# An audio-tower kernel on one core: two output buffers in turn, and tiles moved by DMA laid on even lines

## The chip, the cores and the metric

The kernel runs on one NeuronCore of one Trainium2 chip. The metric is the device time of one execution in microseconds (us). The kernel before takes 646.61 us, the median of three runs (645.93 to 646.90). A core has five engines that run their own instruction streams and meet through semaphores: PE (TensorE, matmuls, with weight loads shown as PEld), DVE (VectorE), ACT (ScalarE), POOL (GpSimd) and SP (SyncE, which here only issues DMAs).

## The reference, cut to what matters

The input `x` holds 128 sequences of 375 steps with 64 features. Three state-space layers follow each other, and after each of the first two, neighbouring steps are averaged in pairs (372, 186, then 93 steps are used). Attention over the 93 steps and a mixture of six experts come behind.

```python
for i in range(3):                       # state-space layers
    dbc = x @ W_dbc[i].T                 # 1 + 64 + 64 columns
    delta = softplus(dt * W_dt[i] + b_dt[i])
    h = scan(exp(delta * -exp(A_log[i])), delta * x * B)
    x = (h * C).sum(-1) + D[i] * x
    if i < 2: x = mean of neighbouring steps of x
h = x + attention(layernorm(x))          # 8 heads, second-order features, 93 steps
h = h + experts(layernorm(h))            # router, 6 experts, two of them chosen
return h                                 # (128, 93, 64)
```

## The kernel before, in words

The 128 sequences are worked in 16 groups of 8. A group passes six units: A and B (layer 0, four sequences each: 128 partitions by 744 columns), C (layer 1, all eight sequences, 744 columns), D (layer 2, 372 columns), `att` and `ffn`. Two features-by-sequence halves share the 128 partitions: 64 partitions hold the features of one sequence, 64 those of another.

The order of the work is written out by hand. `ORDER` holds for each engine one text of entries such as `ffn.out:11` (unit, step, group), and `walk` runs through it. So every engine issues its steps in a fixed order, up to five groups interleaved. `need(g, step, back=k)` makes the engine wait until that step of group g-k is done; it waits on a counting semaphore of the engine that does the step, and DMAs have semaphores of their own. Nothing is skipped or reordered at run time: a step that waits holds back all that stands behind it on its engine.

The tiles that the change touches:

- `x_A`, `x_B`, `x_C` (`[128, 3, 372]`, float32) and `x_D` (`[128, 3, 186]`) hold a unit's input. Rows 0 and 1 are written by ACT (L967, from the transposed input) or by POOL (L887, step `pooled`, the pairwise sums of the layer before). Row 2 is a copy of row 1 with the two halves of the partitions exchanged. Step `swap` on SP makes it with two DMAs of 64 partitions each (L759). Step `z` on PE (L1267) and `du` on POOL (L872) read row 2.
- `xin_A` and `xin_B` take the input from HBM, four DMAs a group (L711), in pieces of 256 bytes.
- `osb` (`[93, 8, 64]`, 2,048 bytes a partition) is the output of a group. ACT writes it in step `ffn.out` (L1113) from PSUM, and SP stores it in step `ffn.store` (L763), 744 pieces of 256 bytes. There is one such buffer, so `ffn.out` of group g waits for the store of group g-1. The last group is stored in two halves, one by SP and one by ACT (L1117).
- `decay`, `y_rec`, `attT`, `fin` and the three `hidw` tiles are filled by DMA once at the start (some as views under other names) and hold intermediate results later.

The kernel allocates tiles one behind another in each partition, and their starts fall on multiples of 32 bytes. Counted by their sizes, and with the first tile at byte 16,512 of the partition (a multiple of 64) in the program as built, `decay`, `xin_A`, `xin_B`, all four `x` tiles, `y_rec`, `attT`, `hidw0` and `hidw2` start 32 bytes past a multiple of 64; `fin`, `hidw1` and `osb` start at a multiple of 64. Row 2 of `x_A`, `x_B` and `x_C` lies 2,976 bytes behind the tile's start, so it starts at a multiple of 64, and row 1 starts 48 bytes past one. Row 2 of `x_D` lies 1,488 bytes behind, 48 bytes past a multiple of 64, and row 1 of it starts 8 bytes past one. `osb` starts 64 bytes past a multiple of 256. The four `pm` tiles, which no DMA touches, start in turn at a multiple of 64 and 32 bytes past one.

The part of `ORDER` around the one wait on the output buffer reads as follows. On ACT: `... rqk:14, pm31:13, pm30:13, ffn.out:11, lnorm:14, hid1_0:12, yT3:13, rnorm:14, v1:14, nln:13 ...` (the entries named by a step alone are those of `att` and `ffn`). On PE: `... ffn.gT:12, att.v:14, att.nrow:13, att.nq:14 ...`. On SP: `... C.swap:15, D.swap:15, ffn.store:10, ffn.store:11, ...`.

Of the kernel before, what the change touches and what calls it, by code (L numbers as in the profile page):

```python
# [16 lines left out]

# [3 lines left out]
ALU = mybir.AluOpType  # L21
# [6 lines left out]
P = 128  # L28
# [8 lines left out]
def audio_tower(nc, x, A_log, Dp, W_dbc, W_dt, b_dt, Wqkv, bqkv, Wproj, bproj, temperature,  # L37
# [23 lines left out]
    ctx = ExitStack()  # L61
    with ctx:
        def sb(name, shape, dt=F32):
            return ctx.enter_context(nc.sbuf_tensor(name, shape, dt))

        sems = {}
# [50 lines left out]
        least = sb("least", [P, 4])  # L117
        decay = sb("decay", [P, LAYERS, NS])
        decay_max = sb("decay_max", [P, LAYERS])
# [30 lines left out]

        xin = {u: sb(f"xin_{u}", [XP, 2, XJ, 2, E]) for u in "AB"}
        xs = {u: sb(f"x_{u}", [P, 3, WIDE[u]]) for u in UNITS}
        soft = per_unit("soft")
# [32 lines left out]
        yT = sb("yT", [P, NPAIR, 2 * TOUT])  # L186
        y_rec = sb("y_rec", [P, 2 * TOUT])
        attT = sb("attT", [P, NPAIR, 2, TOUT])
        rh = sb("rh", [P, COLS])
# [8 lines left out]
        gateT = sb("gateT", [P, COLS], BF16)  # L198
        fin = sb("fin", [P, COLS])
        hid1 = sb("hid1", [P, 2, COLS])  # L200
        hid2 = sb("hid2", [P, 2, COLS])
        hidw = [sb(f"hidw{k}", [P, 2, COLS]) for k in range(NEP)]

# [9 lines left out]
        b3_to = attT[0:NX, 3].rearrange("p a n -> p (a n)")[:, 16:16 + P]  # L213
        osb = sb("osb", [TOUT, GB, E])
        flag_f = sb("flag_f", [1, 1])
# [398 lines left out]
        for g_ in range(2 * NG):  # L614
            COUNT["sp A.load", g_] = COUNT["sp B.load", g_] = 64 * (g_ + 1)
            COUNT["sp ffn.store", g_] = 16 * (g_ + 1)
            for u_ in UNITS:
                COUNT[f"sp {u_}.swap", g_] = 32 * (g_ + 1)
        done = {who: sem(f"{who.replace(' ', '_').replace('.', '_')}_done") for who in
                ("pe", "act", "dve", "pool", "sp A.load", "sp B.load", *(f"sp {u}.swap" for u in UNITS), "sp ffn.store")}  # L620

# [30 lines left out]
        def out_of(job, g):  # L652

            return ring[:, BANK[job, g]:BANK[job, g] + JOBS[job][0]]
# [47 lines left out]
        def _(sp):  # L702
# [46 lines left out]
            def do(g, u, s):  # L749
                if u == "prep":  # L750
                    prepare(s)
                if s == "load" and g > 0:
                    need(g, f"pe {u}.xT", back=1)
                    load_x(u, g % NG * GB)
                if s == "swap":
                    need(g, *x_ready(u))
                    need(g, f"pe {u}.z", f"pool {u}.du", f"dve {u}.based", back=1)
                    for r in (0, E):
                        sp.dma_start(xs[u][E - r:2 * E - r, 2, :], xs[u][r:r + E, 1, :]).then_inc(done[f"sp {u}.swap"], 16)  # L759
                if s == "store":  # L760
                    need(g, "act ffn.out")
                    n_out = GB // 2 if g == NG - 1 else GB
                    sp.dma_start(out[bass.ds(g % NG * GB, n_out), :, :].rearrange("b t e -> t b e"),  # L763
                                 osb[:, 0:n_out]).then_inc(done["sp ffn.store"], 16)

# [4 lines left out]
            with sp.If(again != 0):  # L770
                sp.wait_ge(done["sp ffn.store"], 16 * NG)
                sp.wait_ge(sem("last_store"), 16)
                walk(GENERAL["sp"], do, lambda: None)
                sp.wait_ge(done["sp ffn.store"], 32 * NG)
            sp.wait_ge(done["sp ffn.store"], 16 * NG)
            sp.wait_ge(sem("last_store"), 16)
# [3 lines left out]
        def _(pool):  # L780
# [78 lines left out]
            def ssm(g_, u, s):  # L859
# [20 lines left out]
                if s == "pooled":  # L880
                    need(g_, f"pool {u}.y")
                    to = "D" if u == "C" else "C"
                    need(g_, *x_read(to), back=1)
                    pairs = base[u][:].rearrange("p (t two) -> p t two", two=2)
                    to_cols = xs[to][:, 0:2].rearrange("p b c -> p (b c)")
                    at = COLS if u == "B" else 0
                    g.tensor_tensor(to_cols[:, at:at + COLS], pairs[:, :, 0], pairs[:, :, 1], ALU.add).then_inc(me, 1)  # L887

# [50 lines left out]
        def _(act):  # L939
# [126 lines left out]
            def experts(g, u, s):  # L1066
# [41 lines left out]
                if s == "out":  # L1108
                    need(g, "pe ffn.oT")
                    need(g, "sp ffn.store", back=1)  # L1110
                    if g == NG:
                        act.wait_ge(sem("last_store"), 16)
                    a.activation(osb[:].rearrange("t b e -> t (b e)"), out_of("ffn.oT", g)[0:TOUT, 0, :],  # L1113
                                 ACT.Copy).then_inc(me, 1)
                    if g == NG - 1:
                        act.wait_ge(me, COUNT["act ffn.out", g])
                        act.dma_start(out[g * GB + GB // 2:(g + 1) * GB, :, :].rearrange("b t e -> t b e"),  # L1117
                                      osb[:, GB // 2:GB]).then_inc(sem("last_store"), 16)

# [767 lines left out]
```

## Time and profile before

| | |
|---|---|
| median of 3 runs | 646.61 us (645.93 to 646.90) |
| profiled execution, its own time | 645.23 us |
| span of that execution, first to last instruction | 643.5 us |
| instructions | 22,845 |
| PE busy | 567.3 us, 88% of the span |
| DVE busy | 526.0 us, 82% |
| ACT busy | 513.3 us, 80% |
| POOL busy | 436.6 us, 68% |
| DMA | 28.51 MB in 77,574 packets |

The span leaves out 1.7 us of the profiled execution's own time. That execution is 1.4 us faster than the median. An engine's busy time counts only its compute instructions, not waits or the issuing of DMAs. [...] In the chain of work that ended last, each piece is what released the next, so its sum is the span. A DMA's time to landing runs from its issue until its semaphore has its full count.

### The profile page before, as it was taken

The numbers are of one execution on the slowest core, as the hardware profiler recorded it, in microseconds if no ns is written. First come the engines' busy times: TensorE is split into PE (matmuls) and PEld (weight loads), VectorE is DVE, ScalarE is ACT, GpSimd is POOL, SyncE is SP. The second block draws the span as 40 slices with busy tenths as digits, with TensorE's granted clock in tenths as the row PEclk, the third lists the DMA queues.
The fourth block names the chain that finished last, engine by engine and source line by source line (L and its number), as shares of the span: only waits on it lengthen the run. The fifth ranks groups of instructions, "written<-read, shape, count | busy, mean of one in ns | idle before, by whom it ended". The sixth has DMA issues, their size and how long they took to land.

```text
span 643.5 us, 22845 instructions
## 1 busy us (share of the span) xinstructions
PE 567.3 (88%) x9531; PEld 297.8 (46%) x9531; DVE 526.0 (82%) x924; ACT 513.3 (80%) x1044; POOL 436.6 (68%) x597
## 2 busy tenths in 40 slices
PE   2666777899999999999899999999999999989993
PEld 1232323555454545555454455555555544545441
DVE  5898899999979898988888888989898887654342
ACT  1334558889988999999888897999989887878781
POOL 7747799888777877876776777688785866423120
PEclk9986579999999999999999999999999999999997
DMA  3432232132121222122021222131310100000001
GB/s 73 80 83 52 61 69 63 41 66 53 38 56 26 62 59 51 32 57 57 21 63 42 61 45 61 38 68 31 66 23 21 27 20 14 21 14 8 9 13 29
DMA packets 77574, 28.51 MB, mean 44 GB/s; under 512 B 69271, under 2 KB 77463, under 8 KB 77463
## 3 DMA queue, kind: packets, MB, share of 16 engines
q1 hardware_dynamic: 71290, 25.92, 18.7%
q10 hardware_dynamic: 6173, 1.05, 1.0%
q8 instruction: 77, 1.26, 0.8%
q14 instruction: 34, 0.28, 0.1%
HBM read 13.25 MB, written 3.05 MB: 25 GB/s over the span
## 4 chain that ended last, share of the span: by engine, by line
PE 53%; DVE 16%; ACT 15%; POOL 5%; DMA 4%; issue 4%; ACTq 2%; SPq 2%; DVEq 0%; POOLq 0%
PE ring L1267 8%; PE ring L1346 5%; PE ring L1359 5%; PE ring L1454 4%; PE ring L1253 4%; PE ring L1425 3%; PE ring L1434 3%; ACT pm L1050 2%; DVE ring L1716 2%; PE ring L1242 2%; PE ring L1336 2%; PE ring L1222 2%; PE ring L1405 2%; PE ring L1329 1%; DMA x_D<-x_D 1%
## 5 line engine op out<-in xcount | busy, mean ns | idle before, releaser
L1050 ACT ACTIVATE pm<-ring 93x744 f32<-93x744 f32 x128 | 96.3, 782 | 10.8 <-PE ring L1346 9.9
L1346 PE MATMUL ring<-q_exp,qk 32*93 32x372 f32 x512 | 56.2, 507 | 7.5 <-POOL q_exp L894 1.0
L1844 DVE TENSOR_TENSOR hidw<-hid,ring 128x744 f32<-128x744 f32 x48 | 44.3, 923 | 17.8 <-PE ring L1415 13.2
L1359 PE MATMUL ring<-pm,v 97*32 97x93 f32 x2048 | 53.5, 245 | 1.3 <-DVE base_A L1720 0.6
L1093 ACT ACTIVATE hid<-ring,b_col 128x372 f32<-128x372 f32 x96 | 49.4, 568 | 4.2 <-PE ring L1434 3.2
L894 POOL TENSOR_TENSOR q_exp<-qk,mask_q 128x1488 f32<-128x1488 f32 x16 | 43.0, 2685 | 10.1 <-DVE qk L1774 10.1
L1359 PEld LDWEIGHTS ring<-pm,v 97*32 97x32 f32 x2048 | 41.7, 109 | 16.0 <-ACT pm L1050 3.0
L1100 ACT ACTIVATE hid<-ring,b_col 128x744 f32<-128x744 f32 x48 | 42.2, 879 | 7.8 <-PE ring L1425 5.5
L879 POOL TENSOR_TENSOR base_C<-base_C,carry_C 128x744 f32<-128x744 f32 x16 | 28.4, 1777 | 27.0 <-DVE carry_C L1725 19.0
L1425 PE MATMUL ring<-hid,w 64*64 64x372 f32 x384 | 40.2, 488 | 0.6 <-ACT rows_hi_D L974 0.2
L1434 PE MATMUL ring<-nrm_f,w 64*64 64x372 f32 x384 | 39.5, 485 | 0.0
L872 POOL TENSOR_TENSOR du_B<-delta_B,x_B 128x744 f32<-128x744 f32 x16 | 28.6, 1786 | 12.0 <-ACT delta_B L991 11.0
L879 POOL TENSOR_TENSOR base_A<-base_A,carry_A 128x744 f32<-128x744 f32 x16 | 28.3, 1771 | 11.4 <-DVE carry_A L1725 11.4
L1454 PE MATMUL ring<-hidw,w 128*64 128x372 f32 x192 | 34.8, 500 | 0.0
L872 POOL TENSOR_TENSOR du_C<-delta_C,x_C 128x744 f32<-128x744 f32 x16 | 28.8, 1797 | 7.0 <-ACT delta_C L991 7.0
L872 POOL TENSOR_TENSOR du_A<-delta_A,x_A 128x744 f32<-128x744 f32 x16 | 28.7, 1793 | 3.2 <-ACT delta_A L991 2.7
L1346 PEld LDWEIGHTS ring<-q_exp,qk 32*93 32x93 f32 x512 | 17.0, 154 | 27.5 <-POOL q_exp L894 2.9
L879 POOL TENSOR_TENSOR base_B<-base_B,carry_B 128x744 f32<-128x744 f32 x16 | 28.5, 1780 | 0.0
L1712 DVE TENSOR_TENSOR_SCAN carry_B<-dec_B,ring 128x744 f32<-128x744 f32 x16 | 27.2, 1699 | 0.4
L903 POOL TENSOR_SCALAR oh<-logit 93x48 f32<-93x48 f32 x16 | 5.5, 341 | 32.3 <-DVE logit L1812 21.0
L1712 DVE TENSOR_TENSOR_SCAN carry_A<-dec_A,ring 128x744 f32<-128x744 f32 x16 | 27.2, 1698 | 0.2
L1712 DVE TENSOR_TENSOR_SCAN carry_C<-dec_C,ring 128x744 f32<-128x744 f32 x16 | 27.1, 1695 | 0.2
(366 smaller groups left out, 1753.4 us busy)
## 6 DMA issues: line engine op xcount, KB each, us to landing
xin_A<-in_x_dram SPq DMA_DIRECT2D x62, 93.0 KB
xin_B<-in_x_dram SPq DMA_DIRECT2D x62, 93.0 KB
x_A<-x_A SPq DMA_DIRECT2D x32, 93.0 KB, 3.0
x_B<-x_B SPq DMA_DIRECT2D x32, 93.0 KB, 3.0
x_C<-x_C SPq DMA_DIRECT2D x32, 93.0 KB, 2.2
out_dram<-osb SPq DMA_DIRECT2D x15, 186.0 KB
x_D<-x_D SPq DMA_DIRECT2D x32, 46.5 KB, 1.9
w<-in_L_ffn_expert_w_dram SPq DMA_DIRECT2D x6, 48.0 KB
```

Of the source, the lines that this page charges most:

```text
L872: g.tensor_tensor(halves(du[u][:]), halves(delta[u][:]), xs[u][:, 0::2, :], ALU.mult).then_inc(me, 1)
L879: g.tensor_tensor(base[u][:], base[u][:], carry[u][:], ALU.add).then_inc(me, 1)
L1050: a.activation(pm[q % 2][h][0:TOUT].rearrange("m a j n -> m a (j n)"), out_of(f"att.s{q}{h}", g)[0:TOUT, :, 0:COLS], ACT.Square, bias=2.0, ...
L1093: ins = a.activation(hid1[:, h], out_of(f"ffn.h1_{k}", g)[:, h, 0:COLS], ACT.Relu, bias=b1_col[:, h, k:k + 1])
L1267: ins = mm(o[to:to + E, b, 0:wide], w[r:r + E, r:r + E], src[r:r + E, b, :], start=True, stop=True, tile_position=(r, to))
L1346: ins = mm(o[h][0:TOUT, b, 0:COLS], qk[r:r + 32, 1, q * TOUT:(q + 1) * TOUT], q_exp[r:r + 32, q].rearrange("p j n -> p (j n)"), start=True ...
L1359: ins = mm(o[32 * j:32 * j + 32, 0, h * TOUT:h * TOUT + TOUT], rows[:, at:at + 32], pm[q % 2][h][:, b, j, :], start=(b == 0), stop=(b == 1 ...
L1425: ins = mm(o[to:to + E, h, 0:COLS], w2[r:r + E, k, h], hid1[r:r + E, h], start=True, stop=True, tile_position=(r, to))
L1434: ins = mm(o[E * i:E * i + E, h, 0:COLS], w1[E * h:E * h + E, 2 * k + i], hn[E * h:E * h + E, :], start=True, stop=True, tile_position=(E ...
L1454: ins = mm(o[E * h:E * h + E, 0, 0:COLS], w3[:, k], hidw[k][:, h], start=False, stop=True, skip_group_check=True, tile_position=(0, E * h))
L1712: v.tensor_tensor_scan(carry[u][:], dec[u][:], b_made(u, g), 0.0, ALU.mult, ALU.add).then_inc(me, 1)
L1844: tt(hidw[k][:], hid2[:], out_of(f"ffn.g_{k}", g)[:, :, 0:COLS], ALU.mult).then_inc(me, 1)
```

## The change

It has four parts. `osb` becomes two buffers used in turn by the group's parity, each with a store semaphore of its own, and `ffn.out` now waits for the store of group g-2. A helper `lined` counts the bytes laid so far, each tile rounded up to 32, and puts a gap tile of 32 bytes ahead of a tile that would start off a multiple of 64; `decay`, `xin`, `x`, `y_rec`, `attT`, `fin`, `hidw` and `osb` are made with it. The rows of the `x` tiles grow from 1,488 to 1,536 bytes (from 744 to 768 for `x_D`), and all users see the first 372 (186) columns of each. Because rows 0 and 1 are no longer one contiguous run, `pooled` writes row 0 or row 1 of `x_C` by name for A and B, and both rows of `x_D` through a three-dimensional pattern for C. At its end SP waits on two store semaphores and not one.

```diff
+        LINE, GRAIN = 64, 32
+        laid = [0]
+
         def sb(name, shape, dt=F32):
+            laid[0] += -(-prod(shape[1:]) * {F32: 4, BF16: 2, I32: 4}[dt] // GRAIN) * GRAIN
             return ctx.enter_context(nc.sbuf_tensor(name, shape, dt))
+
+        def lined(name, shape, dt=F32):
+
+            if laid[0] % LINE:
+                sb(f"{name}_gap", [P, GRAIN // 4])
+            return sb(name, shape, dt)
...
-        decay = sb("decay", [P, LAYERS, NS])
+        decay = lined("decay", [P, LAYERS, NS])
...
-        xin = {u: sb(f"xin_{u}", [XP, 2, XJ, 2, E]) for u in "AB"}
-        xs = {u: sb(f"x_{u}", [P, 3, WIDE[u]]) for u in UNITS}
+        xin = {u: lined(f"xin_{u}", [XP, 2, XJ, 2, E]) for u in "AB"}
+        xs = {u: lined(f"x_{u}", [P, 3, -(-WIDE[u] // 16) * 16])[:, :, 0:WIDE[u]] for u in UNITS}
...
-        osb = sb("osb", [TOUT, GB, E])
+        osb = [lined(f"osb{i}", [TOUT, GB, E]) for i in range(2)]
...
-            COUNT["sp ffn.store", g_] = 16 * (g_ + 1)
+            COUNT[f"sp ffn.store{g_ % len(osb)}", g_] = 16 * (g_ // len(osb) + 1)
...
                     sp.dma_start(out[bass.ds(g % NG * GB, n_out), :, :].rearrange("b t e -> t b e"),
-                                 osb[:, 0:n_out]).then_inc(done["sp ffn.store"], 16)
+                                 osb[g % len(osb)][:, 0:n_out]).then_inc(done[f"sp ffn.store{g % len(osb)}"], 16)
...
-            sp.wait_ge(done["sp ffn.store"], 16 * NG)
+            for i in range(len(osb)):
+                sp.wait_ge(done[f"sp ffn.store{i}"], 16 * NG // len(osb))
...
-                    pairs = base[u][:].rearrange("p (t two) -> p t two", two=2)
-                    to_cols = xs[to][:, 0:2].rearrange("p b c -> p (b c)")
-                    at = COLS if u == "B" else 0
-                    g.tensor_tensor(to_cols[:, at:at + COLS], pairs[:, :, 0], pairs[:, :, 1], ALU.add).then_inc(me, 1)
+                    if u == "C":
+                        to_cols, pairs = xs[to][:, 0:2], base[u][:].rearrange("p (b t two) -> p b t two", b=2, two=2)
+                        g.tensor_tensor(to_cols, pairs[:, :, :, 0], pairs[:, :, :, 1], ALU.add).then_inc(me, 1)
+                    else:
+                        to_cols, pairs = xs[to][:, "AB".index(u)], base[u][:].rearrange("p (t two) -> p t two", two=2)
+                        g.tensor_tensor(to_cols, pairs[:, :, 0], pairs[:, :, 1], ALU.add).then_inc(me, 1)
...
                     need(g, "pe ffn.oT")
-                    need(g, "sp ffn.store", back=1)
+                    need(g, f"sp ffn.store{g % len(osb)}", back=len(osb))
                     if g == NG:
                         act.wait_ge(sem("last_store"), 16)
-                    a.activation(osb[:].rearrange("t b e -> t (b e)"), out_of("ffn.oT", g)[0:TOUT, 0, :],
+                    a.activation(osb[g % len(osb)][:].rearrange("t b e -> t (b e)"), out_of("ffn.oT", g)[0:TOUT, 0, :],
                                  ACT.Copy).then_inc(me, 1)
```

The same `lined` stands at `y_rec`, `attT`, `fin` and the three `hidw`. A second path of the kernel, for inputs that the fast path can't take, gets the same edits and isn't run here.

By the count of bytes, all the tiles named start at a multiple of 64 after it, as do rows 1 and 2 of the four `x` tiles. The two `osb` tiles start 192 bytes past a multiple of 256.

## Rows read from the trace of the kernel before

**Rows 1.** The page: busy time of PE, and the granted clock in 40 slices.
```profile
PE 567.3 (88%) x9531; PEld 297.8 (46%) x9531; DVE 526.0 (82%) x924; ACT 513.3 (80%) x1044; POOL 436.6 (68%) x597
...
PEclk9986579999999999999999999999999999999997
```

**Rows 2.** The page: the chain that ended last, shares of the span by engine.
```profile
PE 53%; DVE 16%; ACT 15%; POOL 5%; DMA 4%; issue 4%; ACTq 2%; SPq 2%; DVEq 0%; POOLq 0%
```

**Rows 3.** Waits on DMAs: who waited for whom, us in total, times, longest.
```profile
PEld ring L1267 <- DMA x_B<-x_B: 2.2, 1, 2.2
...
PE ring L1267 <- DMA x_D<-x_D: 1.9, 3, 0.9
...
ACT osb L1113 <- DMA out_dram<-osb: 1.5, 1, 1.5
```

**Rows 4.** The chain in order of time, 555 to 644 us: start, us, what.
```profile
557.30 6.47 DMA out_dram<-osb
...
563.85 0.59 ACT osb L1113
```

**Rows 5.** Timeline 535 to 558 us: group 10's osb write and its store's issue.
```profile
546.17 0.59 ACT L1113 ACTIVATE osb<-ring 93x512 f32<-93x512 f32 x1
...
557.30 0.47 SPq L763 DMA_DIRECT2D out_dram<-osb  x1
```

**Rows 6.** Timeline of PE and POOL, 563 to 572 us; idle time before in brackets.
```profile
563.73 1.08 PE L1336 MATMUL ring<-wv_bd,nrm_a 128*97 128x128 f32 x8
...
565.97 0.52 PE L1367 MATMUL ring<-yT,norm_rows 128*32 128x186 f32 x8 [1.15 <-ACT yT L1057]
...
568.36 2.68 POOL L894 TENSOR_TENSOR q_exp<-qk,mask_q 128x1488 f32<-128x1488 f32 x1 [4.53 <-DVE qk L1774]
...
571.17 0.88 PE L1346 MATMUL ring<-q_exp,qk 32*93 32x372 f32 x8 [0.46 <-POOL q_exp L894]
```

**Rows 7.** Busy time by stretch (PE, PEld, DVE, ACT, POOL, granted clock, DMA share, GB/s).
```profile
571.00:630.60 59.60, 55.18 (x876) 27.29 (x876) 24.88 (x54) 46.49 (x102) 13.00 (x33) 1.00 0.04 10
```

**Rows 8.** Timeline of ACT, its last write of osb; idle time before in brackets.
```profile
635.38 0.59 ACT L1113 ACTIVATE osb<-ring 93x512 f32<-93x512 f32 x1 [6.11 <-PE ring L1461]
```

**Rows 9.** DMA traffic 488 to 492 us, the two swaps of x_A alone: packets, MB, share of 16 engines.
```profile
q1 hardware_dynamic: 160, 0.19, 18.9%
```

**Rows 10.** DMA traffic 477.8 to 482 us, the two swaps of x_B alone.
```profile
q1 hardware_dynamic: 160, 0.19, 19.4%
```

**Rows 11.** DMA traffic 520.7 to 523.2 us: x_D swaps and a store's beginning (26 packets).
```profile
q1 hardware_dynamic: 186, 0.10, 17.8%
```

**Rows 12.** DMA traffic 592 to 598 us: one store of osb.
```profile
q1 hardware_dynamic: 747, 0.19, 14.7%
```

**Rows 13.** DMA traffic 418 to 423 us: loads of xin_A.
```profile
q1 hardware_dynamic: 1188, 0.30, 28.9%
```

**Rows 14.** The page, DMA issues: count, KB each, median us from issue to landing.
```profile
x_C<-x_C SPq DMA_DIRECT2D x32, 93.0 KB, 2.2
...
x_D<-x_D SPq DMA_DIRECT2D x32, 46.5 KB, 1.9
```

**Rows 15.** The chain, whole span: the third and the fifth of five swap pieces.
```profile
316.37 3.56 DMA x_D<-x_D
...
396.69 1.93 DMA x_D<-x_D
```

**Rows 16.** POOL groups by shape: count, busy, mean ns of one, idle before.
```profile
L876 POOL TENSOR_TENSOR h_in<-base_D,carry_D 128x372 f32<-128x372 f32 x16 | 15.8, 986 | 6.6 <-DVE h_mid L1784 2.9 <-DVE carry_D L1725 1.9 <-PE ring L1346 1.5
L872 POOL TENSOR_TENSOR du_D<-delta_D,x_D 128x372 f32<-128x372 f32 x16 | 14.7, 919 | 6.5 <-ACT delta_D L991 6.5
```

**Rows 17.** ACT's writes of the four pm tiles: duration ns min/median/max.
```profile
L1050 ACT ACTIVATE pm<-ring x128: 767/783/795, 110.2 to 603.6; 93x744 f32<-93x744 f32 x128
```

**Rows 18.** Busy time by stretch around a clock drop (columns as in group 7).
```profile
88.60:95.40 6.80, 6.20 (x88) 2.43 (x81) 5.91 (x8) 1.82 (x6) 6.52 (x5) 0.50 0.26 55
95.40:102.20 6.80, 4.48 (x88) 2.03 (x80) 6.72 (x9) 6.47 (x15) 5.21 (x12) 1.00 0.20 49
```

More of the change, by code:

```diff
@@ L16 @@
 from contextlib import ExitStack
+from math import prod
 import concourse.bass as bass
@@ L186, in audio_tower @@
         yT = sb("yT", [P, NPAIR, 2 * TOUT])
-        y_rec = sb("y_rec", [P, 2 * TOUT])
-        attT = sb("attT", [P, NPAIR, 2, TOUT])
+        y_rec = lined("y_rec", [P, 2 * TOUT])
+        attT = lined("attT", [P, NPAIR, 2, TOUT])
         rh = sb("rh", [P, COLS])
@@ L198, in audio_tower @@
         gateT = sb("gateT", [P, COLS], BF16)
-        fin = sb("fin", [P, COLS])
+        fin = lined("fin", [P, COLS])
         hid1 = sb("hid1", [P, 2, COLS])
         hid2 = sb("hid2", [P, 2, COLS])
-        hidw = [sb(f"hidw{k}", [P, 2, COLS]) for k in range(NEP)]
+        hidw = [lined(f"hidw{k}", [P, 2, COLS]) for k in range(NEP)]
         WE = LAYERS * 2 * E
@@ L619, in audio_tower @@
         done = {who: sem(f"{who.replace(' ', '_').replace('.', '_')}_done") for who in
-                ("pe", "act", "dve", "pool", "sp A.load", "sp B.load", *(f"sp {u}.swap" for u in UNITS), "sp ffn.store")}
+                ("pe", "act", "dve", "pool", "sp A.load", "sp B.load", *(f"sp {u}.swap" for u in UNITS), *(f"sp ffn.store{i}" for i in range(len(osb))))}
         BANK = {(w, g): b for w, b in SPARE.items() for g in range(NG, 2 * NG)}
@@ L770, in _ @@
             with sp.If(again != 0):
-                sp.wait_ge(done["sp ffn.store"], 16 * NG)
+                for i in range(len(osb)):
+                    sp.wait_ge(done[f"sp ffn.store{i}"], 16 * NG // len(osb))
                 sp.wait_ge(sem("last_store"), 16)
                 walk(GENERAL["sp"], do, lambda: None)
-                sp.wait_ge(done["sp ffn.store"], 32 * NG)
-            sp.wait_ge(done["sp ffn.store"], 16 * NG)
+                for i in range(len(osb)):
+                    sp.wait_ge(done[f"sp ffn.store{i}"], 32 * NG // len(osb))
+            for i in range(len(osb)):
+                sp.wait_ge(done[f"sp ffn.store{i}"], 16 * NG // len(osb))
             sp.wait_ge(sem("last_store"), 16)
@@ L1117, in experts @@
                         act.dma_start(out[g * GB + GB // 2:(g + 1) * GB, :, :].rearrange("b t e -> t b e"),
-                                      osb[:, GB // 2:GB]).then_inc(sem("last_store"), 16)
+                                      osb[g % len(osb)][:, GB // 2:GB]).then_inc(sem("last_store"), 16)
             def load(dst, src):
```

## The prediction

> **What bounds the kernel now.** I read the page first, then the chain that ended last, then the waits on DMAs, and last the stretches in which a DMA stands on the chain. PE is busy for 88% of the span [rows 1] and has 53% of the chain, while DMA has 4% [rows 2]. So only a transfer for which somebody waits can pay. Those waits are few: the longest is 2.2 us of PE on a swap of x_B, three swaps of x_D cost PE 1.9 us together, and ACT waits once for a store, 1.5 us [rows 3]. What this change can win lies in a few us of 643.5.
>
> **Part 1, the second output buffer.** It takes away the wait of ACT for the store before. There were 15 such waits, and the trace shows idle time at one, before the write at 563.85: 1.54 us by the times (the store's piece of the chain ends at 563.77 and the write follows) [rows 3, 4]. How it comes about shows in SP's order. ACT had filled the buffer of group 10 by 546.8. But SP, whose order puts that store behind the D swap of group 15, issues it at 557.30 [rows 5], and the store takes 6.47 us [rows 4]. With two buffers group 11 needs the store of group 9, long landed. Group 10's store itself stays as late as it is, since SP's order is unchanged.
>
> How much of 1.54 us reaches the end? Behind the blocked write on ACT stand in order lnorm, two hid1 halves and yT3 of att; the last of them releases PE's nrow, which starts at 565.97 after 1.15 us of idle PE [rows 6]. Its forerunner on PE ends at 563.73 + 1.08 = 564.81 [rows 6]. If ACT comes 1.54 us sooner, yT3 is done at about 564.4, and PE goes on at 564.81: the gain is cut to 565.97 - 564.81 = 1.16 us, and what is late next is PE itself. The rest follows by the same amount: nq, DVE's product, POOL's q_exp (which had been idle 4.53 us), and PE's scores at 571.17, which wait for q_exp [rows 6]. From 571.0 to 630.6 PE is busy 55.18 of 59.60 us at the full clock [rows 7] with no DMA wait in it, so a shift at 571 comes out at the end. I take **-1.1 us**. Bounds: -1.54 if a later wait shrinks too, and 0 if the gap is filled again. The end itself gains nothing: ACT's last write at 635.38 waited 6.11 us for PE and not for a store [rows 8]. The extra semaphore wait of SP at the end is for a store of group 14, landed before that of group 15 is issued: 0.
>
> **Part 2, the even lines.** No view shows a transfer's alignment at work, so I compare transfers that begin at different places. The swaps of x_A (row 2 on a multiple of 64, row 1 48 bytes past one): 18.9% of 16 engines over 4.0 us is 12.1 us for 128 rows of 1,488 bytes, 94 ns each [rows 9]. Those of x_B, placed alike, take 19.4% of 16 x 4.2 us, 13.0 us or 102 ns a row [rows 10]. The rows of x_D (744 bytes, written 48 bytes past a line) take 17.8% of 16 x 2.5 us, 7.1 us, less 0.5 us for 26 packets of the store: 52 ns [rows 11]. Per byte that is 0.070 ns, against 0.064 and 0.069. Small pieces compare as well: loads into xin_A, which starts 32 bytes past a line, 28.9% of 16 x 5 us over 1,188 packets, 19.5 ns [rows 13]; stores out of osb, which starts on one, 14.7% of 16 x 6 us over 747, 18.9 ns [rows 12]. Nothing here grows with a bad start by more than some nanoseconds. Besides, the DMA engines are busy for 29% and 15% during a load and a store [rows 12, 13]: these wait for descriptors or memory, not for room in a line. I take **0 us** for loads, stores and the start.
>
> Bounds for the swaps: a 93 KB pair half lands in 2.2 us, one of 46.5 KB in 1.9 us [rows 14]. So 46.5 KB cost 0.3 us, and if alignment gave half of a 93 KB transfer's data time (0.6 us), a swap would land 0.3 us sooner. Five swaps are on the chain, two of them of 3.56 and 1.93 us [rows 15]; 5 x 0.3 = 1.5 us is the upper end of a gain. At the other end, if rows end up at 102 and not at 94 ns, eight rows on an engine cost 0.06 us more, five times: +0.3 us. I take 0, nearest to the comparison per byte.
>
> [...] The new osb tiles start 192 bytes past a multiple of 256, the old one 64 past. [...]
>
> **Part 3, engines on the moved tiles.** PE, ACT and DVE read the x tiles as rows already, so 768 bytes or 1,536 between them changes no pattern. ACT's writes into the four pm tiles, of which every second one starts 32 bytes past a line, take 767 to 795 ns [rows 17]: an engine doesn't see the line. The pooled sum for x_D becomes two rows of 186 and no longer one of 372. Nearest rows: du_D, two rows by pattern, 919 ns; h_in, the same size in one run, 986 ns [rows 16]. So 0, at worst 0.07 us on each of 16. The gap tiles are never touched.
>
> **The sum.** -1.1 us against the profiled execution: 645.23 - 1.1 = 644.1. That execution is 1.4 us under the median, and I carry the difference over to it: 646.61 - 1.1 = **645.5 us**. A measurement of this kernel can tell about 0.2%, 1.3 us; the forecast lies just within.
>
> **Rivals.**
>
> *Alignment matters after all* (0.20). [...] For it: the chain has an x_D swap of 3.56 us [rows 15], well above the 1.9 us median [rows 14], leave room. Against: the equal prices per byte above. By the upper bound it gives 1.5 us more: 645.5 - 1.5 = 644.0 us. [...]
>
> *The wait is given back* (0.14). The 1.16 us idle of PE could close and another open, because hid1 and q_exp now come at other moments between PE's entries. For it: fixed orders on five engines; a second PE gap before q_exp, 0.46 us, stays [rows 6]. Against: 55.18 busy of 59.60 us behind it [rows 7]. It would leave some 0.2 us: 646.4 us. That the change doesn't act as it says (the count of bytes off from the real addresses) ends at 645.5 as well, since only part 2 would fall.
>
> *A clock drop more* (0.12), the case on the slow side. PE's granted clock falls to 0.5 five times, four of them before 100 us, where PE has gaps, one at the end [rows 1]. The fourth lasts 6.8 us, and the next 6.8 us are back at 1.0 [rows 18]. The change shifts when swaps and loads land in just that part. If PE idles a little more there, a drop of that length may fall behind 100 us, where PE is the chain: 6.8 us at half speed do 3.4 us of work, so 3.4 us are lost: 645.5 + 3.4 = 648.9 us. It decides only if the first 100 us get more gaps in PE's work, and no part of the change adds one. The mirror case, a shorter drop, lies in the low end of the range.
>
> *As forecast* (0.52): 645.0 to 646.1 us, about three tenths of it below 645.3. A rest of 0.02 is left over.
>
> **How the numbers follow.** Faster by over 0.2% (below 645.3): 0.20 + 0.17 of the forecast's own + 0.01 = 0.38. Slower by over 0.2% (above 647.9): 0.12 + 0.02 = 0.14. Within: the rest, 0.48. The range takes in the alignment case with half a microsecond below it, the wait given back and the scatter of the runs (1 us), and leaves out most of the clock case: 643.4 to 647.8 us.
>
> **What would show each step.** Right: no wait of ACT on the store; PE's nrow of group 13 follows its forerunner without idle time; the stretch behind it is as long as before; swaps land in 2.2 and 1.9 us again, and rows take 94 to 102 and 52 ns. Wrong on alignment: landings of the swaps below 2.0 us, xin loads issued faster by SP, or an earlier end of the first 36 us. Wrong on engines: a pooled sum into x_D that is longer than before. The forecast fails if PEclk shows another pattern in the first 100 us, or if the waits on swaps change by more than 1 us together.

## The result, and the profile after

The kernel after takes 639.56 us (median of 4 runs, 639.44 to 640.3) against 646.27 us (4 runs, 645.69 to 646.9) of the kernel before: ratio 0.9902, 95% interval 0.9887 to 0.9917. That is 6.7 us faster. I had forecast 645.5 us and given 643.4 to 647.8 as the range, so both were wrong.

The page of the kernel after: busy time, the granted clock in 40 slices (the share of PE's full clock; every record of it in these traces is 1.0 or 0.5, and a value between them is a mean), the DMA queues (packets, MB, share of 16 engines) and the chain by engine.

```profile
span 637.8 us, 22844 instructions
PE 568.4 (89%) x9531; PEld 299.1 (47%) x9531; DVE 523.7 (82%) x924; ACT 513.2 (80%) x1044; POOL 436.8 (68%) x597
PEclk9999869999999999999999999999999999999996
q1 hardware_dynamic: 71290, 25.92, 17.9%
PE 55%; DVE 16%; ACT 14%; POOL 6%; issue 4%; ACTq 2%; DMA 1%; SPq 1%; DVEq 0%; POOLq 0%
```

PE is as busy as before (568.4 and 567.3 us [rows 1]) in a span that is 5.7 us shorter. DMA has 1% of the chain where it had 4% [rows 2]. Queue q1, which carries the loads that SP issues, the swaps and the stores, moves the same 71,290 packets in a smaller share of the engines: 17.9%, before 18.7% (that line is shown with the second set of experiments). The waits on DMAs that are left:

```profile
PE ring L1212 <- DMA hidw<-in_L_tok_W_dt_dram: 10.5, 1, 10.5
PEld ring L1283 <- DMA x_B<-x_B: 1.8, 1, 1.8
PE ring L1283 <- DMA x_B<-x_B: 1.5, 1, 1.5
```

The wait on the store and PE's three waits on swaps of x_D [rows 3] are gone, and the first matmul, which waits for the load of W_dt, comes at 10.5 us and not at 11.4. The place of the second buffer looks as forecast, ACT's write of osb and PE's nrow following without idle time:

```profile
557.46 0.59 ACT L1129 ACTIVATE osb<-ring 93x512 f32<-93x512 f32 x1
560.00 0.52 PE L1383 MATMUL ring<-yT,norm_rows 128*32 128x186 f32 x8
```

Most of the gain lies at the other end. When one subtracts the starts of the same instruction, the kernel after is 0.9 us ahead at its first matmul, 3.9 us at 79 us and 4.8 us at 399 us, long before the store.

### The profile page after: what moved, and what is told of

Read it like the earlier page. It is cut to its first block, busy times and chain, and to the rows that moved or that the text cites. A ratio compares the mean times of both kernels' runs of the same rounds, so it can differ in the third digit from the quotient of the medians.

```text
span 637.8 us, 22844 instructions
## 1 busy us (share of the span) xinstructions
PE 568.4 (89%) x9531; PEld 299.1 (47%) x9531; DVE 523.7 (82%) x924; ACT 513.2 (80%) x1044; POOL 436.8 (68%) x597
## 3 DMA queue, kind: packets, MB, share of 16 engines
q1 hardware_dynamic: 71290, 25.92, 17.9%
## 4 chain that ended last, share of the span: by engine, by line
PE 55%; DVE 16%; ACT 14%; POOL 6%; issue 4%; ACTq 2%; DMA 1%; SPq 1%; DVEq 0%; POOLq 0%
PE ring L1283 8%; PE ring L1362 6%; PE ring L1375 6%; PE ring L1470 5%; PE ring L1269 4%; PE ring L1441 3%; PE ring L1450 3%; PE ring L1258 2%; ACT pm L1066 2%; DVE ring L1732 2%; PE ring L1238 2%; PE ring L1421 2%; PE ring L1352 2%; DVE hidw L1860 2%; ACT hid L1116 1%
## 5 line engine op out<-in xcount | busy, mean ns | idle before, releaser
L1860 DVE TENSOR_TENSOR hidw<-hid,ring 128x744 f32<-128x744 f32 x48 | 44.3, 923 | 17.9 <-PE ring L1431 13.3
L893 POOL TENSOR_TENSOR base_C<-base_C,carry_C 128x744 f32<-128x744 f32 x16 | 28.4, 1777 | 27.1 <-DVE carry_C L1741 19.1
L893 POOL TENSOR_TENSOR base_A<-base_A,carry_A 128x744 f32<-128x744 f32 x16 | 28.3, 1771 | 10.9 <-DVE carry_A L1741 10.8
```

Of the source, the lines that this page charges most:

```text
L893: g.tensor_tensor(base[u][:], base[u][:], carry[u][:], ALU.add).then_inc(me, 1)
L1860: tt(hidw[k][:], hid2[:], out_of(f"ffn.g_{k}", g)[:, :, 0:COLS], ALU.mult).then_inc(me, 1)
```

## The experiments

Each was timed against the kernel before on the same chip, 4 to 12 runs of it beside 11 to 26 of the kernel before. The time of the kernel before scatters there by more than in the runs above, from 641.9 to 647.5 us. So I read a time by its ratio, and the place of a gain in the traces.

A note on the places. The texts of expectation count bytes from the kernel's first tile. In the built program that tile stands at byte 16,512, which is 128 past a multiple of 256. So "160 past a multiple of 256" there is 32 past one in the partition, and so on; behind the quotations I give the places in the partition. The kernel before has xin_A and xin_B at 32, the kernel after at 64.

**First set: the parts of the change, each alone.** The two buffers without any new place:

```diff
-        osb = sb("osb", [TOUT, GB, E])
+        osb = [sb(f"osb{i}", [TOUT, GB, E]) for i in range(2)]
...
-                    need(g, "sp ffn.store", back=1)
+                    need(g, f"sp ffn.store{g % len(osb)}", back=len(osb))
```

> The kernel before with the two output buffers alone; no tile begins elsewhere than before and x keeps its rows. The osb theory (the placement costs nothing, the whole gain comes from the buffers): about 639.6 us, 6.7 below the kernel before. The theory of lines (the buffer gives what the comparison of the two traces shows at 562 to 566 us, 1.2 us, and the rest comes from where transferred tiles begin): 645.1 us, 1.1 to 1.3 below; no ACT wait on the store of osb at 562, and the start of the trace (DVE's row_w at 23 us taking 2.6 us behind POOL, three waits on x_D near 320, 354 and 398 us) as before. The accident theory (the gain is mostly a pattern of the first 30 us and of the clock, which nearly any edit disturbs): 1.2 below too, give or take some 2 us, with a start that differs from the one before.

Measured 644.32 us, ratio 0.9995 (0.9974 to 1.0016). The whole gain is not here, and what is here is too small to be measured.

The change with one buffer left:

```diff
-        osb = [lined(f"osb{i}", [TOUT, GB, E]) for i in range(2)]
+        osb = [lined(f"osb{i}", [TOUT, GB, E]) for i in range(1)]
```

> The kernel after with one output buffer instead of two: even lines and padded rows alone. The theory of lines: 5.5 us below the kernel before (some 640.8 us), with the wait of ACT on the store of osb back at 557 and PE's nrow late by 1.2 us, and PE's first matmul at 10.5 us as after. The osb theory: no more than 0.5 us below the kernel before. The accident theory: anything between 1 and 5.5 below, by whether DVE's row_w at 21 to 25 us still falls ahead of POOL's memset of v.

Measured 639.62 us, ratio 0.9929 (0.9905 to 0.9952): as the theory of lines had it. The gain lies in the places.

The padded x tiles alone (`[P, 3, 384]` and `[P, 3, 192]`, on even lines, with the new form of the pooled sums):

> The kernel before with only the four x tiles padded to whole lines and on even ones, and the pooled additions in the form that padding needs; everything else where it was. The theory of lines: the swaps of x_D land soon enough that the three waits of PE on them (1.9 us in all) are gone, and nothing is gained in the first 30 us: 1.2 to 1.9 us below the kernel before. The accident theory: the waits on x_D are as long as before and the time differs only by what the first 30 us do. The osb theory: no difference (within 0.3 us).

Measured 644.88 us, ratio 1.0004 (0.9984 to 1.0024). A miss of the theory of lines: rows of x on whole lines are worth nothing that can be measured.

The tiles of the first loads alone, by a version of `sb` that puts them on multiples of 64 and every other tile where it was *modulo 64* (`laid` counts the bytes laid so far, `was` those of the kernel before, and `lay` makes a tile):

```diff
+        EVEN = ('decay', 'y_rec', 'attT', 'fin', 'hidw0', 'hidw1', 'hidw2')
...
+        def sb(name, shape, dt=F32, was_row=None):
+            want = 0 if name in EVEN else was[0] % 64
+            if laid[0] % 64 != want:
+                lay(f"{name}_gap", [P, 8], F32)
...
```

> The kernel before with only the tiles of the first loads (decay, y_rec, attT, fin, hidw0 to hidw2) beginning on even lines; x, xin and osb as before. The theory of lines: these loads land sooner (PE's first matmul at 10.5 instead of 11.4 us), which is worth 0.9 to 1.2 us by 20 us; if DVE's row_w then runs ahead of POOL's memset of v, another 1.7 us, so 1 to 3 us below the kernel before, and the waits on x_D stay. The accident theory: the same 3 us though the loads themselves gain less than 1. The osb theory: no difference (within 0.3 us).

Measured 640.07 us, ratio 0.9928 (0.9901 to 0.9955): nearly the whole gain. But the trace spoke against the reason. The packets that had become cheaper were the 256-byte ones that load xin, from 20.4 to 18.1 ns in the mean, through the whole run, and xin was not among the tiles moved to even lines. The gap ahead of `decay`, and the one that restores the parity behind it, had moved xin by 64 bytes. Keeping a place modulo 64 had been too coarse a control.

**Second set: which tile, and is it the line?** Here every tile keeps its place modulo 256 except those named:

```diff
+        def sb(name, shape, dt=F32):
+            want = was[0] + {'xin_A': 64, 'xin_B': 64}.get(name, 0)
+            if (laid[0] - want) % 256:
+                lay(f"{name}_gap", [P, (want - laid[0]) % 256 // 4])
...
```

> The kernel before with xin_A and xin_B alone begun 64 bytes further on (at 224 instead of 160 past a multiple of 256), so still on odd 32-byte lines; every other tile at its old place modulo 256. Packets of 256 bytes that load xin took 20.4 ns in the mean in the kernels of 644 to 646 us (three in ten over 20 ns) and 18.1 ns in those of 640 us (none over 20), and in the kernel with even start tiles xin had moved by just these 64 bytes without becoming even. New theory (the place of xin modulo 128 or 256 bytes sets the price of its packets, and these load the first 30 us): 18.1 ns and 639.5 to 640.5 us, 4.5 below the kernel before. The theory of even lines: 20.4 ns and no difference (within 0.5 us). The accident theory: anything between 640 and 644.5, with packets of 20.4 ns.

Measured 639.95 us, ratio 0.9931 (0.9912 to 0.9949), packets of 18.1 ns. Xin alone, still on an odd line, brings the gain. The complement, the tiles of the first loads on even lines with xin held:

> The kernel before with decay, y_rec, attT, fin and hidw on multiples of 64 bytes as in the first such run, but with xin, x, osb and all other tiles at their old place modulo 256 (xin at 160). The theory of xin's place: packets of 20.4 ns and no difference from the kernel before (within 0.7 us). The theory of even lines: 18.1 ns and some 640 us, as in the first run with these tiles even. A mixture (the loads of W_dbc into hidw gain too): PE's first matmul between 10.5 and 11.4 us and a time between 640 and 644.

Measured 644.75 us, ratio 1.0005 (0.9989 to 1.0021), packets of 20.4 ns. The theory of even lines falls with these two.

All tiles moved together:

```diff
+        sb("gap", [P, 16])        # 64 bytes; [P, 32] for 128
         ident = sb("ident", [P, P])
```

> The kernel before with 64 empty bytes ahead of all its tiles: no tile changes its place modulo 64, nothing else is edited. The theory of xin's place: packets of 18.1 ns and 639.5 to 640.5 us, that is the whole gain of the change without any of its edits. The theory of even lines and the osb theory: no difference (within 0.5 us).

Measured 640.29 us, ratio 0.9930 (0.9907 to 0.9954).

> The kernel before with 128 empty bytes ahead of all its tiles: xin begins at 32 past a multiple of 256 instead of 160. Where the place modulo 128 decides: packets of 20.4 ns and about 644.5 us, no difference. Where the place modulo 256 decides: packets nearer to 18.1 ns and 640 us, if 32 is one of the good places. The theory of even lines and the osb theory: no difference.

Measured 639.37 us, ratio 0.9913 (0.9889 to 0.9936). Either of these lines, an empty tile that nothing touches, has a ratio whose interval overlaps that of the whole change (0.9887 to 0.9917). Queue q1 on the pages of the kernel before (the line is the same with the first tiles even and xin held) and of the kernel with 128 empty bytes:

```profile
q1 hardware_dynamic: 71290, 25.92, 18.7%
```
```profile
q1 hardware_dynamic: 71290, 25.92, 17.7%
```

**Third set: the reverse, and the other places.** The kernel after with xin put back where the kernel before has it, and x again on its own even line:

```diff
+        sb("xin_gap", [P, 56])
-        xin = {u: lined(f"xin_{u}", [XP, 2, XJ, 2, E]) for u in "AB"}
+        xin = {u: sb(f"xin_{u}", [XP, 2, XJ, 2, E]) for u in "AB"}
+        sb("x_gap", [P, 8])
```

> The kernel after, whole (two output buffers, padded rows of x, every other transferred tile on an even line), but with xin_A and xin_B begun at 160 past a multiple of 256 bytes, where the kernel before has them. The theory of xin's place: packets of 20.4 ns and the time of the kernel before (644 to 645 us on this chip, ratio 0.998 to 1.002): the edits that are left are worth nothing. Where the rest of the change had a gain of its own that the place of xin alone had covered: 640 to 643 us.

Measured 644.16 us, ratio 0.9997 (0.9981 to 1.0012), q1 at 18.9% again. The rest of the change together is worth nothing that can be measured.

The edit of the second set with other numbers, xin alone:

> The kernel before with xin_A and xin_B alone begun on a multiple of 256 bytes (0 instead of 160), all other tiles at their old place modulo 256. Where a destination row of 256 bytes costs by how it lies across a boundary, a row on the boundary is at least as cheap as one at 192, 224 or 32: 18 ns or less a packet and 640 us or a little less. Where 160 was one bad place among eight and the others are alike: 18.1 ns and 640 us. The theory of even lines has no forecast left here but the same 640 us.

> The kernel before with xin_A and xin_B alone begun at 96 past a multiple of 256 bytes, on an odd 32-byte line. Where only the place modulo 128 counted with 96 good and 32 bad, 32 past 256 would have been bad, and it was not; so a period of 128 is excluded and the forecast is open between two: bad places are those from 64 to 160 or so (packets of 20.4 ns, 644.5 us), or 160 alone is bad (18.1 ns, 640 us). The second is taken as likelier, since 192 and 224 are good beside it.

> The kernel before with xin_A and xin_B alone begun at 128 past a multiple of 256 bytes, so each row of 256 bytes lies as 128 + 128. Where a row is dear when the smaller part on either side of the boundary has over 64 bytes (96 + 160 and 160 + 96 were dear, 32 and 64 beside 224 and 192 were not): packets of 20.4 ns or more and 644.5 us. Where only places that are no multiple of 64 can be dear: 18.1 ns and 639.5 us, though 128 is an even line as well.

> The same with xin_A and xin_B at 64 past a multiple of 256 bytes: each row lies as 192 + 64. By the rule of the smaller part: cheap, 18.1 ns and 639.5 us, the mirror of the kernel after (64 + 192). Where the first part must be small for the row to be cheap, 32 past (224 + 32) would have been dear, and it was not; so any other outcome leaves no simple rule.

In the order of the quotations they took 638.41, 644.18, 639.21 and 640.18 us: the first and the last came as expected, the second and the third did not. By place in the partition (a row of xin is 256 bytes and follows the last one, so all rows of a tile lie alike):

| xin starts past a multiple of 256 at | a row lies as | ns a packet | ratio, 95% interval | count in the expectations |
|---|---|---|---|---|
| 0 | 256 | 18.1 | 0.9912 (0.9883 to 0.9942) | 128 |
| 32 (before) | 224 + 32 | 20.4 | 1 | 160 |
| 64 (after) | 192 + 64 | 18.1 | 0.9902 (0.9887 to 0.9917) | 192 |
| 96 | 160 + 96 | 18.1 | 0.9931 (0.9912 to 0.9949) | 224 |
| 128 | 128 + 128 | 18.1 | 0.9910 (0.9888 to 0.9933) | 0 |
| 160 (all tiles moved) | 96 + 160 | 18.1 | 0.9913 (0.9889 to 0.9936) | 32 |
| 192 | 64 + 192 | 18.1 | 0.9935 (0.9914 to 0.9955) | 64 |
| 224 | 32 + 224 | 20.3 | 0.9991 (0.9978 to 1.0004) | 96 |

By the count, 96 and 160 were dear; I had read this as "both parts of the row over 64 bytes" and expected half and half to be dear too, and it was cheap. The places in the partition put all eight in order: of the places on a 32-byte grid just those two are dear at which a row leaves 32 bytes alone on one side of a 256-byte boundary. All four even lines are cheap, and so are two of the four odd ones. So the change's rule keeps clear of the two dear places, and is stricter than these loads need. Two rows are not of xin alone: at 64 the ratio is that of the whole change, second buffer included (0.9929 with one buffer), and at 160 all tiles are moved. Why just these two places are dear, no run shows.

The nanoseconds are means of the recorded packets over stretches in which SP's loads into xin run and no store does (some 30,000 packets a kernel). The page has the same thing in the rate. Traffic around a full set of loads, from 418 to 423 us in the kernel before and from 413 to 418 us in the kernel after (GB/s in 40 slices):

```profile
GB/s 0 0 53 74 68 35 18 176 45 68 74 74 74 70 72 72 74 72 72 68 72 70 72 72 55 68 59 66 66 63 66 59 63 63 59 66 57 66 59 63
```
```profile
GB/s 0 0 0 2 16 14 27 74 178 72 68 63 72 72 70 74 72 72 70 74 74 74 74 70 74 70 74 70 74 70 74 74 74 74 70 70 74 74 70 70
```

Both begin at 70 to 74 GB/s. In the kernel before the rate falls to some 60 in the second half; in the kernel after it stays. By packets, the four loads of a set take 17.9, 18.8, 21.8 and 22.1 ns each in the kernel before and 17.9, 18.0, 18.0 and 18.0 in the kernel after (medians of the 26 sets in each with no store beside them). So the dear place costs the first load of a set nothing, and the third and fourth over a fifth. The pace falls with it: from the last packet of one load to the last of the next, the third takes 1.53 us in the kernel before and 1.37 in the kernel after, the fourth 1.75 and 1.45.

**Fourth set: how 2 ns a packet become 5 us.** Xin_A alone moved, then xin_B alone (the edit of the second set with one name):

> The kernel before with xin_A alone moved by 64 bytes (to 224); xin_B stays at the dear place 160. Where each of the two carries its part (the loads of xin_A are ahead of W_dbc and W_dt at the start, those of xin_B are ahead of the swap of x_B at 63 us): half the gain, 641.5 to 643 us, PE's first matmul near 10.9 us, and the wait of PE on the swap of x_B near 68 us still 1.7 us or more. Where the start alone makes the gain: 640 us with that wait as it was. Where only the loads of xin_B count: 644 us.

Measured 642.17 us, ratio 0.9959 (0.9942 to 0.9976).

> The kernel before with xin_B alone moved by 64 bytes (to 224); xin_A stays at the dear place 160. Where the two halves add (xin_A alone gave 2.7 us of 4.7): 642 to 643 us, the first matmul between 10.9 and 11.4 us (the loads ahead of W_dbc and W_dt are xin_A's), and PE's wait on the swap of x_B near 68 us down to about 1 us from 1.7 to 2.6. Where xin_B's part lies in the start alone: the same time with that wait as before. Where xin_B counts for nothing: 644.5 us.

Measured 641.98 us, ratio 0.9956 (0.9942 to 0.9970). Each tile carries about half, -2.7 and -2.8 us, and the paths are as expected. Rates from 5 to 11 us, xin_A alone moved, then xin_B alone:

```profile
GB/s 80 137 242 246 143 106 145 143 82 171 247 212 138 80 73 70 75 72 72 73 72 73 68 73 70 140 229 91 70 103 205 126 97 70 70 61 72 73 68 70
```
```profile
GB/s 125 191 253 157 60 97 121 116 135 207 253 138 55 60 58 62 63 61 61 63 60 65 61 65 61 61 61 61 80 179 171 80 70 106 212 140 73 73 68 73
```

The flat part between 7 and 9 us runs at 68 to 75 GB/s in the one and at 55 to 65 in the other: it follows the place of xin_A, and what stands behind it on the queues comes later by that. The wait on the swap of x_B follows xin_B. PE's z of B, first with xin_A moved, then with xin_B moved (idle time in brackets):

```profile
68.04 1.52 PE L1278 MATMUL ring<-x_B,m_quad 64*64 64x372 f32 x8 [1.69 <-DMA x_B<-x_B]
```
```profile
66.51 1.52 PE L1278 MATMUL ring<-x_B,m_quad 64*64 64x372 f32 x8 [1.00 <-DMA x_B<-x_B]
```

In SP's order of the kernel before this swap is issued at 63.36 us behind four loads of xin_B:

```profile
58.70 4.55 SPq L711 DMA_DIRECT2D xin_B<-in_x_dram  x4
63.36 1.96 SPq L759 DMA_DIRECT2D x_B<-x_B  x2
```

All profiles together, starts of the same instructions in us. "Dear" are the kernel before and the five others with both tiles at a dear place, "cheap" the nine with both at a cheap one and no further edit of PE's work:

| | dear, mean (range) | cheap, mean (range) | difference |
|---|---|---|---|
| PE's first matmul | 11.5 (11.4 to 11.7) | 10.6 (10.3 to 10.9) | -1.0 |
| PE's transposition of fin | 21.0 (20.7 to 21.3) | 19.3 (19.1 to 19.5) | -1.6 |
| PE's z of B, group 2 | 69.3 (68.6 to 70.0) | 65.2 (64.4 to 66.0) | -4.1 |
| its wait on the swap before it | 1.7 to 2.6 | 0.7 to 1.6 | |
| DVE's quad_A, group 2 | 79.0 (77.8 to 80.0) | 74.0 (73.2 to 74.7) | -5.0 |

The ranges don't overlap. At 79 us the whole gain is there; from there to the last instruction the dear kernels take 562.7 to 565.2 us and the cheap ones 563.0 to 565.7, which is the scatter of the times. On DVE, whose instructions come in the same order in all of them, three waits carry 2.7 of the 5.0 us, by the means of both groups: 1.0 at the first matmul, 0.7 at `w_mean`, which waits for the load of fin (1.0 and 0.3 us), and 1.0 at quad_B of group 2 (at 71 us), which waits for PE's z of B and so for the swap (1.4 and 0.3 us). The rest comes in small pieces, most of it between 19 and 43 us, and was not followed piece by piece. So the dearer packets act where the work waits for loads and for the swaps behind them, in the filling of the pipeline. The later loads are as much cheaper, and what they are cheaper by doesn't show in the time.

**Two suspicions that fell.** The first comparison showed DVE's row_w at 23.28 us taking 2.60 us in the kernel before, beside POOL's memset of v, and 0.60 in the kernel after. Such a block came in two of the six dear kernels only (2.60 and 2.79 us; 0.52 in the other four), and those two were not the later ones at 69 us (68.6 and 68.6, the four 69.1 to 70.0). It is made up again by then.

The other was the clock. PE is given work ahead of its first wait:

```diff
             pe.wait_ge(sem("ident"), 2)
+            for _ in range(36):
+                mm(ring[:, 7, 0:P], ident[:], ident[:], start=True, stop=True)
```

> The kernel before with 128 empty bytes ahead of its tiles (639.4 us when it was run alone), and on PE, before its first wait on a load, 36 multiplications of ident with ident whose result nothing reads; they take some 8 us of the 10 that PE stands idle there. It asks what turns 1 us at the start into 5 at the end. Where PE's idle start is what lowers its clock between 30 and 100 us (granted clock 0.97 over the run), the clock stays higher there and the time is 2 to 3 us below 639.4. Where the clock's low stretches come from what PE does after 27 us, the time is 639.4 within 1 us. Where more activity at the start uses up something that later work needs, the low stretches grow and the time rises by 1 to 4 us.

Measured 637.6 us, ratio 0.9895 (0.9872 to 0.9919), beside 0.9913 (0.9889 to 0.9936) without it. The stretch from 16 to 56 us (PE, PEld, DVE, ACT, POOL, granted clock, DMA share, GB/s), with the warm-up and without:

```profile
16.00:56.00 40.00, 28.65 (x218) 13.37 (x218) 35.34 (x95) 15.48 (x26) 24.76 (x35) 0.50 0.36 78
```
```profile
16.00:56.00 40.00, 29.39 (x226) 13.87 (x220) 35.55 (x96) 15.62 (x26) 24.95 (x35) 1.00 0.36 78
```

The granted clock of these rows, 0.50 and 1.00, looks like an effect of the warm-up, and is none. The trace's first record of the clock stands at 5.3 us with the warm-up and at 56.7 us without it, and the view counts a stretch ahead of the first record as 1.00. The matmuls say what PE really had. PE's z of A, eight matmuls, with the warm-up, without it, and later in the kernel after, where a record grants the full clock:

```profile
20.56 1.52 PE L1270 MATMUL ring<-x_A,m_quad 64*64 64x372 f32 x8
```
```profile
20.34 1.52 PE L1268 MATMUL ring<-x_A,m_quad 64*64 64x372 f32 x8
```
```profile
73.68 0.85 PE L1283 MATMUL ring<-x_A,m_quad 64*64 64x372 f32 x8 [0.18 <-DVE carry_B L1728]
```

The row with the warm-up lies wholly in a stretch recorded at 0.50, and z takes 1.52 us in it as it does without the warm-up. So both are at half the full clock there, and DVE does the same in the 40 us (95 and 96 instructions, 35.3 and 35.6 us busy). In each of the seventeen kernels without the warm-up, PE's z of A and B and row of A that lie ahead of the first record (which comes at 26 to 60 us) are slow in the same way: one matmul of z takes 821 ns or more (but for the last four in two kernels, 537 to 571 ns, which run across the first record at 49.8 us), where most take 470 to 520 behind 110 us, at the full clock. The warm-up gave PE the high clock only from 5.3 to 15.6 us, and no gain of it in the time is shown.

Nor does the clock sort the kernels. Up to DVE's quad_A of group 2, PE has the high clock for 7 to 18 us in the six dear kernels and for 9 to 19 us in the nine cheap ones. So the clock is no cause of the gain.

All together, the kernel after with xin on a multiple of 256 by the count and the warm-up:

> The kernel after with xin_A and xin_B on a multiple of 256 bytes (the four x tiles too, as they follow) and with the 36 idle multiplications ahead of PE's first wait: the version that the runs point to. Where the parts add (0 to 1 us for the place, 1 to 2 for the warm-up): 637 to 638.5 us, 1 to 2 under the kernel after. Where the warm-up's 637.6 was scatter: 639 to 640 us, the time of the kernel after.

Measured 639.65 us, ratio 0.9915 (0.9889 to 0.9942). The 1 to 2 us that I had expected of the warm-up are not there. No version beats the kernel after by more than can be measured.

## Why the prediction was wrong

**The step that failed** is in part 2: "I take 0 us for loads, stores and the start." What stood at nothing there is worth nearly the whole gain, 4.3 to 6.4 us by the medians of the eight cheap kernels with one buffer. I had the row that bears on it, 19.5 ns a packet for xin_A [rows 13], and read it in three wrong ways. I held it against a store out of osb, 18.9 ns [rows 12], which is another transfer, and found a small difference; the same load at another place takes 18.1. I took a mean over most of a set of four loads, in which the first hides what the third and fourth cost (17.9 against 22 ns). And I set bounds for the swaps alone, so the loads had none. From [rows 13] one could have read the fall from 72 to 60 GB/s in the same answer, whose slices I did not look at.

**The reason given for it**, that the engines are busy for 29% and so "wait for descriptors or memory, not for room in a line", was none; what the engines wait for no run shows. The share of the engines hardly tells the two kernels apart: from 5 to 11 us it is 52% before and 50% after, with 2,557 and 2,748 packets. In the third load of a set one engine starts a packet every 66 ns before and every 59 after (1.53 and 1.37 us for 372 packets on 16 engines), and records 21.8 and 18.0 ns for each. So the packet takes 4 ns longer and the pause behind it 3 ns, and a low share doesn't tell whether a dearer packet slows the loads. Why the pause grows too stays open.

**Part 1, -1.1 us**, had the mechanism right and the size wrong. From PE's nrow of group 12 to that of group 13 the kernel before takes 26.7 us and the two-buffer kernels 25.5, which is the 1.1 us of the forecast. But twelve of the fifteen kernels with one buffer take 25.7 to 25.8 us, with waits of 0.5 to 0.6 us on ACT and 0.1 to 0.2 on PE, and three (the kernel before among them) take 26.7 to 26.9. The write of osb comes 6.3 to 6.6 us after the issue of the store in all fifteen, and 5.8 us after it with two buffers. I had sized a rare form of the wait from one execution. The usual gain is 0.25 us; in the pair of profiles compared above it is 1.2 us, since the kernel before is one of the three there.

**Part 3, 0 us**, holds. The pooled sums take 810 ns in the new form as in the old, pm 782 ns in both, and the padded x tiles alone give a ratio of 1.0004.

**The rivals.** "Alignment matters after all" had the right sign and a chance of 0.20, but bound it to the landings of the swaps and gave 644.0 us. The price came in the packets of the loads, 20.4 ns in the mean against 18.1. The median landing of x_D went from 1.9 to 2.3 us, where it should have shrunk (it is 2.2 us with the two buffers alone too, where no tile moves). And PE's waits on x_D, 1.9 us together before, come to 0.5 us with 64 empty bytes and to 2.0 us with xin alone moved, where no x tile changes from odd to even: they scatter. "A clock drop more" did not come. The prediction also took the first 36 us for the full clock and counted five drops; by the matmuls (z of A takes 1.52 us at 20 to 22 us, 0.85 at the full clock) PE is at half the full clock ahead of the first record in every one of the seventeen kernels without the warm-up, and the trace of the kernel before has six drops after that, two of them at the end (from 631 and from 638 us). In the chances a rest of 0.02 was given out as 0.01 and 0.02, which changes nothing.

**The new place of osb**, 192 past a multiple of 256 where it was 64, could be left out of the sum: packets of stores take 18.9 ns in the kernel before, at 64, and 19.5 in the kernel after, at 192 (means of the five or six stores with no other transfer beside them), a step of 0.6 ns. With osb on a multiple of 256, in the last kernel, they take 17.6 ns, and at 128 past one, with 64 empty bytes, 19.0. So the start on a boundary shows for a read as well; no one waits for these stores once there are two buffers. For the loads a multiple of 32 bytes is not enough to be cheap: all eight places of xin are one, and two of them are dear (20.4 and 20.3 ns against 18.1). What lies behind it no run shows.

**Of the signs that I named** "xin loads issued faster by SP, or an earlier end of the first 36 us" stood for an error in part 2, and both came: SP spends 138.8 us on issuing its 124 loads of xin before and 134.8 after, and what PE starts at 36 us comes 3.0 us sooner. So did "the waits on swaps change by more than 1 us together" (PE's go from 4.2 to 1.9 us) and another pattern of PEclk in the first 100 us.

## What to carry to other kernels

When one tile of many is moved, all behind it move too: compare placements modulo 256 bytes, tile by tile, before a gain is put down to the edit that was meant. For rows loaded in 256-byte pieces, keep a start from leaving 32 bytes alone across a 256-byte boundary (here 22 ns a packet against 18 in the last loads of a set), and judge the price from those and not from the mean (19.5 ns in [rows 13]). A dearer packet in a transfer that no one waits for in the steady state (20.4 against 18.1 ns in the mean) can still be near 1% of the time (ratios of 0.9910 to 0.9935 with xin alone moved), if the first loads and the swaps queued behind loads wait for it.

## What the runs showed of the hardware that I had not expected

A 256-byte packet into SBUF costs 22 ns in a running burst (the third and fourth load of a set) when the row lies as 224 + 32 or 32 + 224 across a 256-byte boundary, and 18 ns at the other six places; the first load of the burst takes 17.9 ns at all eight. Why the burst's first loads are spared wasn't tried. Nor was it tried whether other sizes of piece behave so; rows of 1,488 bytes showed nothing at the places used here (a ratio of 1.0004 with the x tiles alone moved). And PE at work from the start (9.4 of the first 11 us) had the high clock from 5.3 to 15.6 us (eight matmuls of row of A at 15 us take 0.57 us, in the kernel after 0.85) and was at half of it behind that, like the kernels in which it idles at first (z of A takes 1.52 us in both). A granted clock of 1.00 ahead of the trace's first record of the clock is not to be trusted (that 1.52 us stands in a row of 1.00): the durations of like matmuls are.
